# First stretch of a selective-scan and mixture-of-experts kernel rebuilt: halves of x, selector matmuls for the first unit, one 1024-wide product with C, replicas of the first chunk issued by SP alone

**Profiler page.** One profiled execution on the slowest core, in us unless ns is written; L12 is line 12 of the kernel. 1 busy time (PEld: TensorE's weight loads), 2 busy tenths in 40 slices (PEclk: granted clock), 3 DMA queues, 4 the chain that ended last, 5 costly groups with the idle time before them and its releaser, 6 DMA issues. The chain is left out here.

```text
span 320.0 us, 4220 instructions
## 1 busy us (share of the span) xinstructions
PE 274.6 (86%) x1223; PEld 140.9 (44%) x1223; DVE 275.3 (86%) x324; ACT 223.5 (70%) x434; POOL 234.6 (73%) x223
## 2 busy tenths in 40 slices
PE   0682699969899999697999999878999998899983
PEld 0331334434644653134566464126554564462472
DVE  3697299975999989997999989899999999999973
ACT  1157288599858896779758975999675684787620
POOL 2207055458899996666989998849989897889764
PEclk9996959999999999789799999999999999999997
DMA  6929990005182830041743800050289600000002
GB/s 170 306 70 210 246 199 3 0 0 123 39 182 61 197 66 0 0 117 20 161 101 68 199 0 3 0 124 11 59 181 203 152 0 0 2 1 1 0 3 66
DMA packets 16758, 26.76 MB, mean 84 GB/s; under 512 B 4264, under 2 KB 9759, under 8 KB 16735
## 3 DMA queue, kind: packets, MB, share of 16 engines
q1 hardware_dynamic: 16246, 25.44, 34.1%
q10 hardware_dynamic: 488, 1.05, 1.1%
HBM read 8.52 MB, written 1.18 MB: 30 GB/s over the span
## 5 line engine op out<-in xcount | busy, mean ns | idle before, releaser
L376 POOL TENSOR_TENSOR hc<-hs,Ct 128x512 f32<-128x512 f32 x126 | 157.7, 1275 | 34.4 <-DVE hs L807 32.7
L807 DVE TENSOR_TENSOR_SCAN hs<-dec,pdbu 128x1024 f32<-128x1024 f32 x64 | 146.3, 2285 | 8.2 <-ACT dec L507 2.6
L507 ACT ACTIVATE dec<-rep,negA 128x512 f32<-128x512 f32 x128 | 87.6, 722 | 8.7 <-DMA rep<-dt_u 5.7
L798 DVE TENSOR_TENSOR pdbu<-rep,pB 128x1024 f32<-128x1024 f32 x64 | 78.6, 1228 | 11.9 <-DMA rep<-dt_u 6.5
L980 PE MATMUL px<-xnT,w 128*128 128x512 f32 x128 | 65.4, 619 | 7.9 <-ACT xnT L566 5.9
L986 PEld LDWEIGHTS px<-w,hT 128*128 128x128 f32 x512 | 62.0, 196 | 18.7 <-ACT hT L622 9.7
L986 PE MATMUL px<-w,hT 128*128 128x128 f32 x512 | 64.6, 282 | 4.7 <-ACT hT L622 4.7
L622 ACT ACTIVATE hT<-px,cols 128x512 f32<-128x512 f32 x64 | 43.2, 690 | 29.6 <-PE px L980 15.6
L461 POOL TENSOR_TENSOR acc<-acc,ysc 128x512 f32<-128x512 f32 x29 | 37.4, 1290 | 14.1 <-ACT ysc L611 9.5
L611 ACT ACTIVATE ysc<-px,score 128x128 f32<-128x128 f32 x116 | 32.8, 366 | 16.5 <-PE px L986 16.5
L909 PE MATMUL py<-hc,rsel 128*32 128x512 f32 x256 | 41.7, 610 | 1.8 <-POOL hc L376 1.8
(11 more groups left out here) (111 smaller groups left out, 235.9 us busy)
## 6 DMA issues: line engine op xcount, KB each, us to landing
rep<-dt_u SPq DMA_DIRECT2D x124, 128.0 KB, 2.4
Ct<-c_rows SPq DMA_DIRECT2D x16, 256.0 KB, 5.0
w<-in_L_ffn_W SPq DMA_DIRECT2D x1, 1024.0 KB
out<-xn SPq DMA_DIRECT2D x4, 256.0 KB, 2.5
x_sb<-in_L_attn_x SPq DMA_DIRECT2D x1, 768.0 KB, 5.2
hc<-in_L_attn_conv_w ACTq DMA_DIRECT2D x1, 512.0 KB, 4.4
rep<-dt_u ACTq DMA_DIRECT2D x4, 128.0 KB, 3.9
x_sb<-in_L_attn_x SPq DMA_DIRECT2D x1, 256.0 KB, 5.2
```

The costliest lines, as they stand in the source:

```text
L376: eng.tensor_tensor(hc[:, n % HC_RING, i, :], hs[:, n % HS_RING, i, :], Ct[:, k % 2, j, :], ALU.mult).then_inc(hc_last if n == UNITS - 1 e ...
L507: act.activation(dec[:, n % DEC_RING, i, :], rep[:, q, 0, :], ACT.Exp, scale=negA[:, q, j:j + 1])\
L798: dve.tensor_tensor(pdbu[:, :, :], rep[:, 2 * pair:2 * pair + 2, 1, :], pB[:, m % 2:m % 2 + 1, :].to_broadcast([P, 2, CH]), ALU.mult).then ...
L807: dve.tensor_tensor_scan(hs[:, n % HS_RING].rearrange("p b t -> p (b t)"), dec[:, n % DEC_RING].rearrange("p b t -> p (b t)"), pdbu[:, :, ...
```

**Timings so far.**

- time, median of 3 runs: 320.62 us (319.8 to 320.76)
- profiled execution, its own time: 321.84 us
- span of the profiled execution: 320.0 us
- VectorE busy: 275.3 us (86%)
- TensorE busy: 274.6 us (86%)
- GpSimd busy: 234.6 us (73%)
- ScalarE busy: 223.5 us (70%)

**Task.**

```python
def _L0_attn_ref(x, ...):            # x 8 x 256 x 128, DIN 256, S 16 states, R 64, K 4 taps, float32
    xn = x * rsqrt(mean(x * x) + eps) * norm_w
    xi, z = split(xn @ W_in)
    xc = silu(causal_conv(xi, conv_w) + conv_b)
    dt, Bm, Cm = split(xc @ W_x)
    dt = softplus(dt @ W_dt + b_dt)
    dA = exp(dt[..., None] * -exp(A_log))
    dBu = (dt * xc)[..., None] * Bm[:, :, None, :]
    h[t] = dA[t] * h[t-1] + dBu[t]                     # scan over the 256 positions
    y = (einsum('blds,bls->bld', h, Cm) + D_skip * xc) * silu(z)
    return x + y @ W_out
def reference(x, ...):
    xn = layernorm(x)
    s = _L0_attn_ref(xn, ...)
    g = silu(_L0_ffn_ref(xn, ...))                     # 8 experts of 128 -> 256 -> 128, the top 2 kept
    return x + s * g
```

**Modification.**

- x of the first chunk is loaded in two halves by two queues and normalised, transposed and projected by halves. `conv_w` is loaded as one row and spread over the partitions by a matmul; TensorE also gets idle matmuls (`keep_busy`).
- The selectors are built on GpSimd (one of them by a reduce on VectorE); the first chunk's layer norm moves to ScalarE; the table load and the exp of A_log move ahead of dt.
- For unit 0, matmuls with copy selectors (`x0`, `x1`, `d0`, `d1`) make the copies of x and of dt in PSUM; ScalarE takes the decays from there, and VectorE the product. The softplus of the second half (`second`) comes inside the loop at step 0.
- All replica transfers of the first chunk are issued by SP, those of pair 1 ahead of those of pair 0.
- The product with C is one instruction of 1024 per partition in place of two of 512, and LAG is 5 in place of 4. The tables of the loop are placed anew.

```diff
-PRE_JOBS = ["tr", "xc0", "xc1", "dt", "v0", "v1", "tn", "m0a"]
+PRE_JOBS = ["tr", "xc0", "xc1", "dt", "x0", "v0", "x1", "v1", "d0", "d1", "tn", "m0a"]
 EARLY = {
-    0: ["gl", "m1a"], 1: ["m1b"], 2: ["z1", "m0b"], 5: ["z0"], 8: ["gs"], 9: ["gb"],
+    0: ["gl", "z1"], 1: ["z0", "m1a"], 3: ["m1b"], 6: ["m0b"], 8: ["gs"], 11: ["gb"],
...
-    "gate": [0, 1, 3, 5, 6], "gate_e": [0], "gate_p": [2, 3, 4],
+    "second": [0], "gate": [2, 3, 4, 4, 7], "gate_e": [0], "gate_p": [1, 3, 5],
 }
 LEAD = 2
-LAG = 4
+LAG = 5
...
+        def replicas(eng, q):
+
+            b, r = divmod(q * GD, P)
+            for i in range(GROUP):
+                eng.dma_start(rep[GD * i:GD * (i + 1), q], dt_u[r:r + GD, b]).then_inc(rep_in[q // 2], 16)
...
+            sp.dma_start(x_sb[:, 0, 0:TPC // 2], xv_dram[:, 0:TPC // 2, :]).then_inc(x_in[0], 16)
+            sp.dma_start(win[:, :], W_in[:, :]).then_inc(w_in, 16)
...
                 for q in (2 * pair, 2 * pair + 1):
-                    if k == 0 and q == 1:
-                        continue
-                    b, r = divmod(q * GD, P)
-                    for i in range(GROUP):
-                        sp.dma_start(rep[GD * i:GD * (i + 1), q], dt_u[r:r + GD, b]).then_inc(rep_in[pair], 16)
+                    replicas(sp, q)
 
             for k in range(CHUNKS):
                 repeat_C(k)
                 for pair in range(PAIRS):
-                    repeat_dt_u(k, pair)
+                    repeat_dt_u(k, pair ^ 1 if k == 0 and pair < HALF_PAIRS else pair)
...
-            for i in range(2):
-                eng.tensor_tensor(hc[:, n % HC_RING, i, :], hs[:, n % HS_RING, i, :], Ct[:, k % 2, j, :],
-                                  ALU.mult).then_inc(hc_last if n == UNITS - 1 else hc_done, 1)
+            eng.tensor_tensor(hc[:, n % HC_RING], hs[:, n % HS_RING], Ct[:, k % 2, j:j + 1, :].to_broadcast([P, 2, CH]),
+                              ALU.mult).then_inc(hc_last if n == UNITS - 1 else hc_done, 1)
...
+            def selectors():
+
+                pool.wait_ge(consts, 4)
+                for q in range(2):
+                    pool.tensor_copy(csel[:, q], ident[:, None, q * GD:(q + 1) * GD].to_broadcast([P, GROUP, GD]))\
+                        .then_inc(setup, 1)
+                for j in range(QUADS):
+                    at = RANK + GROUP * j
+                    pool.tensor_copy(sel[:, j], ident[:, at:at + GROUP, None].to_broadcast([P, GROUP, GD]))\
+                        .then_inc(selected, 1)
+                pool.wait_ge(vec_c, 1)
+                for b in range(DB):
+                    pool.tensor_scalar(skip[:, b, :], ident[:, :], cols[:, V_DS + b:V_DS + b + 1], None, ALU.mult)\
+                        .then_inc(selected, 1)
+
+            def rest_roots():
...
+            selectors()
+            pool.wait_ge(B_copied, 1)
+            for i in range(2):
+                wait_emptied(pool, f"x{i}", 0)
+                pool.tensor_tensor(xB[:, i], xB[:, i], B_first, ALU.mult).then_inc(xB_done, 1)
+            rest_roots()
...
-            act.dma_start(cwb.rearrange("p d k -> p (d k)"),
-                          conv_w.rearrange("d a k -> a (d k)").to_broadcast([P, DIN * TAPS])).then_inc(w_tap, 16)
+            act.dma_start(x_sb[:, 0, TPC // 2:TPC], xv_dram[:, TPC // 2:TPC, :]).then_inc(x_in[1], 16)
+            act.dma_start(cw_row.rearrange("p a b -> p (a b)"), conv_w.rearrange("d a k -> a (d k)")).then_inc(w_row, 16)
...
+                if (job, k) == ("tr", 0):
+                    act.wait_ge(tr_half, 1)
+                    act.activation(xrT[:, 0, PAD:PAD + SEQ], src[:, 0:SEQ], ACT.Copy, scale=cols[:, V_NW:V_NW + 1])\
+                        .then_inc(xr_half, 1)
...
+                elif job in ("x0", "x1"):
+                    ins = act.activation(xB[:, int(job[1])], src[:, :], ACT.Copy)
+                elif job in ("d0", "d1"):
+                    i = int(job[1])
+                    act.wait_ge(negated, GROUP)
+                    ins = act.activation(dec[:, 0, i, :].rearrange("p (b t) -> p b t", b=BPC)[:, :, 1:],
+                                         src[:, :].rearrange("p (b t) -> p b t", b=BPC)[:, :, 1:], ACT.Exp,
+                                         scale=negA[:, i, 0:1])
...
             for job in PRE_JOBS:
+                if job == "xc0":
+                    normalise(0)
                 empty(job, 0)
                 if job == "xc0":
                     wait_emptied(act, "xc0", 0)
                     act.activation(xc[:, 0, 0], xv[:, 0], ACT.Silu).then_inc(silu_first, 1)
-                if job == "dt":
+                if job == "xc1":
                     act.preload_act_table_set("natural_log_exp_and_others")
+                    act.wait_ge(w_alog, 16 * GROUP)
+                    act.activation(alog[:, :, :, :], alog[:, :, :, :], ACT.Exp).then_inc(expA, 1)
                 if job == "v0":
-                    act.activation(alog[:, :, :, :], alog[:, :, :, :], ACT.Exp).then_inc(expA, 1)
-            act.wait_ge(far_done, 1)
-            for i in range(GROUP):
-                act.dma_start(rep[GD * i:GD * (i + 1), 1], dt_u[GD:2 * GD, 0]).then_inc(rep_in[0], 16)
-            act.wait_ge(negated, GROUP)
-            for n in range(LEAD):
+                    wait_filled(act, "v0", 0)
+                    act.activation(ev[:, 0, :], bank_of("v0", 0)[:, :], ACT.Abs, bias=cols[:, V_BDT:V_BDT + 1])\
+                        .then_inc(abs_done, 1)
+                    act.wait_ge(abs_done, 1)
+                    act.activation(ev[:, 0, :], ev[:, 0, :], ACT.Exp, scale=-1.0).then_inc(e_done, 1)
+                    act.wait_ge(B_spread, 1)
+                    act.activation(B_first, pB[:, 0, :], ACT.Copy).then_inc(B_copied, 1)
+                    act.wait_ge(e_done, 1)
+                    act.activation(lg1p[:, 0, :], ev[:, 0, :], ACT.Ln, bias=1.0).then_inc(l_done, 1)
+                if job == "d1":
+                    log1p_exp(0, 1)
+            for n in range(1, LEAD):
...
-            def normalise():
-
-                dve.wait_ge(ln_rstd, 1)
-                for i in range(TPC):
-                    last = dve.tensor_scalar(xn[:, 0, i, :], x_sb[:, 0, i, :], mv[:, i, 0:1], rstd[:, i:i + 1],
-                                             ALU.subtract, ALU.mult)
-                last.then_inc(ln_xn, 1)
-
-            def scale_rows():
-
-                dve.wait_ge(ln_mv, 1)
-                dve.wait_ge(rms_r, 1)
-                for i in range(TPC):
+            def scale_rows(g):
+
+                dve.wait_ge(ln_mv, g + 1)
+                dve.wait_ge(rms_r, g + 1)
+                for i in NORM[g]:
                     last = dve.tensor_scalar(xr[:, i, :], x_sb[:, 0, i, :], mv[:, i, 0:1], rr[:, i:i + 1],
                                              ALU.subtract, ALU.mult)
-                last.then_inc(rms_xr, 1)
-
+                last.then_inc(rms_xr if g == 1 else rows_half, 1)
+
+            def weigh_taps(b):
+
+                for t in range(TAPS):
+                    dve.tensor_tensor(wtap[:, t, b * P:(b + 1) * P], win[:, b * P:(b + 1) * P],
+                                      taps[:, b * P:(b + 1) * P, t], ALU.mult).then_inc(tapped, 1)
+
+            taps = pdbu[:, :, :].rearrange("p a b -> p (a b)").rearrange("p (d k) -> p d k", k=TAPS)
             stats(0)
-            scale_rows()
-
-
-            dve.wait_ge(w_tap, 16 * N_TAP)
-            for t in range(TAPS):
-                dve.tensor_tensor(wtap[:, t, :], win[:, 0:DIN], cwb[:, :, t], ALU.mult).then_inc(setup, 1)
-
+            stats(1)
+            scale_rows(0)
+            scale_rows(1)
+            dve.wait_ge(w_in, 16)
+            dve.wait_ge(cw_spread, 1)
+            weigh_taps(1)
+            weigh_taps(0)
+            dve.wait_ge(consts, 4)
+            dve.tensor_reduce(rsel[:, :], ident[:, :].rearrange("p (i d) -> p d i", i=GROUP), AX.X, ALU.add)\
+                .then_inc(selected, 1)
 
             src = bank_of("xc0", 0)[:, :].rearrange("p (b t) -> p b t", b=BPC)
             x0 = xv[:, 0].rearrange("p (b t) -> p b t", b=BPC)
             order = [("xc0", 0)]
             wait_filled(dve, "xc0", 0)
+            dve.wait_ge(w_tap, 16)
             dve.wait_ge(vec_c, 1)
             dve.tensor_scalar(x0, src, cw[:, TAPS - 1:TAPS], cols[:, V_CB:V_CB + 1], ALU.mult, ALU.add)\
                 .then_inc(conv_step, 1)
@@ -721,17 +794,11 @@
                 ins = dve.scalar_tensor_tensor(x0[:, :, t:], src[:, :, 0:SEQ - t], cw[:, TAPS - 1 - t:TAPS - t],
                                                x0[:, :, t:], ALU.mult, ALU.add)
                 ins.then_inc(*((conv_step, 1) if t < TAPS - 1 else (dve_emptied, 1)))
-            normalise()
-            dve.wait_ge(consts, 4)
-            for j in range(QUADS):
-                at = RANK + GROUP * j
-                dve.tensor_copy(sel[:, j], ident[:, at:at + GROUP, None].to_broadcast([P, GROUP, GD])).then_inc(setup, 1)
+            stats(2)
+            dve.wait_ge(expA, 1)
```

(143 more changed lines are left out.)

111 lines of the change are left out of this document (59 added, 52 removed), and 29 rows, old and new, of the table TABLE.

**Effect.** Change in run time: -2.8%.

The changed kernel takes 311.26 us (309.05 to 312.08, 4 runs) where the kernel before, run beside it, takes 320.21: a ratio of 0.9717, 95% interval 0.9654 to 0.978. Its profiled execution has a span of 310.3 us (its own time 312.08), 9.7 less than before; both profiled executions are among the longer ones of their kernels.

What follows compares the result with a forecast made beforehand. The prediction took VectorE's alternating products and scans to hold the kernel from about 45 us on. Sum: 320.6 - 9.5 (earlier start) + 0.5 (denser early work, colliding transfers) = 311.6, rounded down to 311 us; range 307.5 to 315.5.

Steps and rivals of the forecast that it cites:

- The end moves with the start, as VectorE's work after it is the same: Whole kernel: scan 2 starts 9.5 us earlier, and the end moves with it because VectorE's later work is unchanged.
- VectorE has hardly a gap from 45 us on: Loop: VectorE alternates a 1.23 us product and a 2.29 us scan; only the stretch before has idle time to give.
- a few closed gaps: End of the sum: 311.6 us rounded down to 311 for gaps closed by the new order.
- The convolution at 12 us and dt_u at 24: First stretch: convolution's first step moves from 14.3 to about 12 us, first half of dt_u from 27.8 to about 24.
- Scan 0 at 30, scan 2 at 38: First scans: scan 0 at about 30 us, scan 1 at 34, scan 2 at about 38 instead of 47.5.
- the term for the sixteen transfers: Replicas: eight transfers for unit 1, about 0.6 us issue each and 3 us to land; eight more for scan 2.
- nothing or a few tenths: GpSimd's 1024-wide product: halves instructions, not elements; two of 1.28 us already fit under the 3.5 us pace.
- The way to a slower kernel: Each chunk: reordered jobs make ScalarE late for decays; five more 2.2 us waits eat 9 us, more give 322; slower 0.03.

**Why the prediction was right in the time, and where its steps missed.**

The forecast was 311 us (307.5 to 315.5); measured were 311.26, a ratio of 0.9717 (0.9654 to 0.978). It put the whole gain of 9 us on an earlier start of the scans and nothing on the rest. The total and the direction hold; the account behind them holds only in part.

**The main cause.** The gain comes from an earlier first unit together with an order of chunk 0's first steps that lets the next units keep the lead. Three kernels with the new tables of the loop and the wide product show it. With the first stretch and the first steps of chunk 0 as before, the time was 319.07 us (ratio to before 0.9994): nothing. With the new first stretch it was 316.02 (0.9853, 4 runs). With the new order of the first steps too, which is the changed kernel, it was 311.26 (0.9717, 4 runs, none as long as the shortest of the other four). So the two together are worth 7.8 us between the medians (2.8% by the ratios), and 4.8 of them (1.4%) come only with the new order of the first steps. With the first stretch new and all else as before it is worth 0.6% (ratio 0.9939).

What joins the two is the gate in chunk 0. Unit 0 needs no replica now, so scan 0 starts at 34.16 us instead of 39.61. In the old order VectorE then takes the gate's sum ahead of unit 1's product, ScalarE's exp for it stands behind unit 2's decay, and that waits for replicas that land at 38 to 41 us. Putting only these early steps back in the changed kernel made the sum wait 4.81 us, moved scan 1 from 38.04 to 43.97 us and the time to 316.02. In the kernel before, VectorE's first product waited for replicas itself (until 38.15 us), and the gate's sum came at 41.80 without a wait. Two things stay open: in the traces the new first stretch gains nothing from scan 1 on under the old first steps, though the medians are 3.1 us apart; and the new first steps without the new first stretch were not run.

**"The end moves with the start, as VectorE's work after it is the same" held in part.** VectorE's busy time is indeed the same (275.3 and 275.5 us) and a start lost at the gate was lost at the end. But in the profiled pair only 3.8 of 9.7 us stand at scan 3; 4.3 more come in the loop and 1.6 behind the last scan. The step that missed is the reading that VectorE has hardly a gap from 45 us on and only the start has idle time to give: from 45 us to the last scan VectorE was idle for 20.9 us before and for 15.6 after. The forecast counted the new order only as a risk and as a few closed gaps (0.6 us). Nor does a gain at the start always last: without the idle matmuls scan 7 came 4.2 us earlier than in the changed kernel and the last scan 2.1, as VectorE waited for scan 8's decay for 5.2 us in place of 2.9.

**The convolution at 12 us and dt_u at 24 were missed in the changed kernel's profiled execution** (15.12 and 28.64, later than before). The missed step is that the forecast put no time on TensorE's path ahead of the convolution, though the change fills it: 16 idle passes, the spreading of conv_w, 8 idle passes, all ahead of the transposes of x, whose first half was ready by 5.7 us. With the idle matmuls left out the spreading started at 3.69 us instead of 5.72, the convolution at 10.90, dt_u was ready at 24.42 and scan 0 started at 29.93, close to the forecast's own times (12, 24 and 30). So the idle matmuls account for the 4.2 us, with 2.0 ahead of the spreading and 2.1 behind it. The kernel then took 310.59 us, no different within the runs. The rate of the first matmuls matters as much: in the profiled execution of the new first stretch with the old loop, idle matmuls included, the convolution came at 11.55 and dt_u at 25.06, as the spreading took 2.33 us in place of 3.78 and the 8 idle passes behind it 1.16 in place of 2.08. The Trainium skill, TensorE: Matmul & The Clock Gate, "What's actually happening", says that how many slow matmuls stand at a kernel's start varies from run to run of one kernel; these two traces agree (3.78 and 2.33 us for the same four passes), though here the column of the granted clock reads 1.00 in both.

**Scan 0 at 30, scan 2 at 38: both late by 4 to 7 us** (34.16 and 44.66). About 4.6 of it is the late dt_u. From dt_u to scan 2 the forecast had 14 us; the replicas that scan 2 needs landed 12.1 us (changed kernel) and 13.1 us (first stretch alone) after dt_u, so the term for the sixteen transfers was good. The other 2 us at scan 2 are the gate's work, for which the forecast had no term: its sum, which waits for ScalarE's exp, holds the product of unit 2 until 42.03 us, 1.3 us after the replicas, and 1.4 us of VectorE's work for it now lie between that product and scan 2, where before they lay partly behind scan 2; by scan 3 the difference to before has grown from -2.8 to -3.8.

**The wide product as "nothing or a few tenths": right alone, wrong in the changed kernel.** In the kernel before it changed nothing (320.51 us, ratio 1.002), as forecast. In the changed kernel, two products of 512 in its place cost 5.1 us (316.34 against 311.26, each the median of 4 runs that do not overlap; ratios 0.9856 and 0.9717, 1.4% apart, whose intervals just touch). VectorE never waited for the product in the changed kernel, with either width, so GpSimd's pace was no limit to it, as the forecast said; what it left out is that an instruction's width also decides which engine gives way. Of the 5.6 us between the two profiled spans, this is shown for 1.1: at the end the last product, on VectorE, meets a sum on GpSimd and takes 2.37 us as two instructions, 1.23 as one. The other pieces were seen but not traced to the width. 1.0 us is replicas that land later and 1.5 us a longer wait for scan 8's decay, with a lower granted clock of TensorE from 46 to 50 us (0.63 against 1.00); both also stand in the kernel with the wide product and the old first steps of chunk 0 (replicas at 41.3 us, a granted clock of 0.50 from 43 to 46 us, a wait of 4.4). 2.0 us are small differences in the loop; TensorE waited for the product with C for 20.5 us in all with two instructions and 13.3 with one, but whether that is what reached VectorE is not shown. So most of the product's price in the changed kernel stays unexplained. The Trainium skill, SBUF — State Buffer, "Who interferes with whom", says that a VectorE instruction with two inputs in SBUF contends with a GpSimd instruction that reads SBUF, and one of them waits for the other; the end of both traces agrees (whichever had to wait took about 1.1 us longer). The product with B and the scan, each with one of its inputs in PSUM, keep means of 1.23 and 2.29 us in both traces.

**The way to a slower kernel, decays that come late under the new order,** is real: the new tables alone took 321.66 us (ratio 1.0035), with a wait of 4.4 us for a decay at scan 8. It didn't grow to five such waits. (The forecast's sum for it is loose: five waits of 2.2 us are 11 us, which already give 322.)

So the total came out right partly because misses cancelled: at scan 3 the profiled pair had 3.8 us of the 9.5 forecast, and the loop and the tail, put at nothing, gave 5.9.

**What to carry to other kernels.**

A head start for the first unit is worth only what the next units can keep: read which instruction of each in-order engine stands between unit 0 and unit 1, and what it waits for; an order that was harmless while everything waited for the same transfer turns into a wait once one unit no longer does. Parts of a change that are laid out for each other can't be priced one by one: here the first stretch, the loop's tables and the wide product measured -0.6%, +0.35% and +0.2% alone, and -2.8% together with the new order of the first steps. When matmuls are moved onto a starting path, count every one that stands ahead of them, idle ones too, and price them at both rates seen.

**What the runs showed of the hardware beyond the forecast.**

- The same instructions at a kernel's start can differ by 3.6 us between executions (convolution at 15.12 and 11.55 us), by the rate at which TensorE takes its first matmuls; 16 idle passes from 2.02 us on did not settle it. Leaving all idle matmuls out moved the convolution to 10.90 us and the kernel's time by no more than the noise (310.59 against 311.26 us).
- Two engines on SBUF: one 1024-wide product on VectorE beside a sum on GpSimd took 1.23 us and the sum 2.36; two of 512 beside it took 2.37 together and the sum 1.67.
- A 1024-wide product on GpSimd takes 2383 ns where two of 512 take 2 x 1275, 6.5% less by work of the same size.
